# Three reorderings inside the sliding-window attention of a four-block kernel: PE, DVE and POOL each swap two steps

### What is the reference?

```python
def _layer(x, wqkv, qs, ksc, wo, lg, lb, w1, b1, w2, b2):      # N = 2048, D = 256, 8 heads of 64
    h = shift_token(x)
    q, k, v = split(h @ wqkv)                  # to heads
    q = l2norm(q) * qs
    k = l2norm(k) * ksc
    q, k = rotary_xpos(q, k)                   # t * cos * scale + rotate_half(t) * sin * scale
    o = local_attention(q, k, v)               # 16 windows of 128 queries, 256 keys each, masked softmax
    x = x + o @ wo
    ...                                        # shifted layernorm, w1, a * gelu(g), w2
    return x

x = x + jnp.tanh(g_xattn[0]) * _L0_xattn_ref(...)
x = x + jnp.tanh(g_ffn[0]) * _L0_ffn_ref(...)
x = x + jnp.tanh(g_xattn[1]) * _L1_xattn_ref(...)
x = x + jnp.tanh(g_ffn[1]) * _L1_ffn_ref(_layernorm(x), ...)   # two such layers
```

### Which lines change?

In each of the three instruction lists two neighbours trade places: on PE `apply(w, 0)` is issued ahead of `spread(w)`, on DVE `rotate(w + 2)` ahead of the splitting of weights, and on POOL `cross(w + 2)` ahead of `expand(w)`. No instruction, wait or buffer is added or taken away.

```diff
@@ -2063,8 +2063,8 @@
                     if inside(w):
                         for g in range(2):
                             turn_probs(w, g)
+                        apply(w, 0)
                         spread(w)
-                        apply(w, 0)
                         apply(w, 1)
 
@@ -2319,10 +2319,10 @@
                         straighten(w + 2)
                     if inside(w + 3):
                         sum_squares(w + 3)
+                    if inside(w + 2):
+                        rotate(w + 2)
                     if w in SPLIT_AT:
                         split_weights(SPLIT_AT.index(w))
-                    if inside(w + 2):
-                        rotate(w + 2)
                     if w == ST - 2:
@@ -2397,10 +2397,10 @@
                 split_input(3)
                 for w in range(ST + 1):
+                    if inside(w + 2):
+                        cross(w + 2)
                     if inside(w):
                         expand(w)
-                    if inside(w + 2):
-                        cross(w + 2)
                     if inside(w + 4):
```

### Where does the old version spend its time?

How to read it: one execution, slowest core, us unless ns; L and a number is a source line. 1 busy time by engine, 2 the same in 40 slices (tenths; PEclk the granted TensorE clock), 3 DMA queues, 4 the chain that set the end, 5 groups by cost and what they waited for, 6 DMA issues and landing times. The chain is left out here.

```text
span 3175.7 us, 70897 instructions
## 1 busy us (share of the span) xinstructions
PE 2944.6 (93%) x29314; PEld 1468.7 (46%) x29314; DVE 2212.8 (70%) x2700; ACT 1941.7 (61%) x2641; POOL 383.0 (12%) x483
## 2 busy tenths in 40 slices
PE   5999999999999999999999897899996997989988
PEld 3444444444444444444444555222224666556655
DVE  6888888887878888888878876100006886768866
ACT  5665655655656656656556523799993765247641
POOL 0000000000000000000000010200002773247710
PEclk8999999999999999999999989999998999999999
DMA  2000000000000000000000002211101000000000
GB/s 79 7 2 2 8 2 2 8 2 9 2 2 8 2 2 8 2 2 4 2 3 2 32 1 74 75 28 27 35 19 52 11 11 23 37 14 18 4 1 27
DMA packets 30033, 51.64 MB, mean 16 GB/s; under 512 B 6071, under 2 KB 22538, under 8 KB 28554
## 3 DMA queue, kind: packets, MB, share of 16 engines
q1 hardware_dynamic: 29706, 46.91, 4.7%
HBM read 41.04 MB, written 5.83 MB: 15 GB/s over the span
## 5 line engine op out<-in xcount | busy, mean ns | idle before, releaser
L734 ACT ACTIVATE a_probs<-PS 128x1024 f32<-128x1024 f32 x928 | 949.3, 1024 | 603.6 <-PE PS L489 601.2
L502 PE MATMUL PS<-a_probs,a_V 64*64 64x512 f32 x7424 | 980.7, 590 | 5.5 <-DVE a_heads_outT L915 5.0
L956 DVE TENSOR_TENSOR a_prob_sums<-a_prob_sums,a_probs 128x1024 f32<-128x1024 f32 x512 | 627.2, 1225 | 154.4 <-ACT a_probs L734 138.7
L953 DVE SCALAR_TENSOR_TENSOR a_prob_sums<-a_probs,a_valid,a_prob_sums 128x1024 f32<-128x1024 f32 x384 | 480.6, 1251 | 71.1 <-ACT a_probs L734 61.4
L489 PE MATMUL PS<-a_Q_hi,a_K_hi 64*64 64x512 f16 x3712 | 385.1, 381 | 5.0 <-ACT a_probs L734 4.2
L1772 ACT ACTIVATE c_probs<-PS 128x1024 f32<-128x1024 f32 (+1 forms) x416 | 382.9, 1080 | 8.4 <-PE PS L1691 6.6
L489 PE MATMUL PS<-a_Q_lo,a_K_hi 64*64 64x512 f16 x3712 | 385.1, 378 | 1.5 <-issue 1.4
L489 PE MATMUL PS<-a_Q_hi,a_K_lo 64*64 64x512 f16 x3712 | 382.5, 377 | 1.6 <-issue 1.6
L502 PEld LDWEIGHTS PS<-a_probs,a_V 64*64 64x64 f32 x7424 | 290.4, 133 | 166.0 <-issue 21.5
L489 PEld LDWEIGHTS PS<-a_Q_hi,a_K_hi 64*64 64x64 f16 x3712 | 118.8, 106 | 275.1 <-issue 269.8
L71 POOL TENSOR_TENSOR b_W_lo<-b_W1T,b_W_hi 128x256 f16<-128x256 f32 x8 | 8.1, 1046 | 1836.3 <-DVE b_W_hi L67 1836.3
(11 more groups left out here) (334 smaller groups left out, 4305.8 us busy)
## 6 DMA issues: line engine op xcount, KB each, us to landing
c_Qop<-q_part SPq DMA_DIRECT2D x96, 64.0 KB, 2.3
c_Kop<-k_part SPq DMA_DIRECT2D x96, 50.0 KB, 2.0
d_raw<-in_l1f_w_dram SPq DMA_DIRECT2D x18, 256.0 KB, 3.1
d_tables<-in_rotary_dram SPq DMA_DIRECT2D x2, 2048.0 KB, 11.3
X<-in_x_dram SPq DMA_DIRECT2D x2, 1024.0 KB, 9.9
out_dram<-X SPq DMA_DIRECT2D x4, 512.0 KB, 3.5
c_cT<-in_ctxT_dram SPq DMA_DIRECT2D x1, 1601.0 KB, 6.5
a_probs<-in_ctx_dram SPq DMA_DIRECT2D x3, 512.0 KB, 5.5
```

Of the source, the lines that this page charges most:

```text
L502: last = nc.tensor.matmul(m.PS[64 * h:64 * h + 64, PVB + g, :], V[e][rows, s, 64 * h:64 * h + 64], probs[n % 4][rows, h * BANK:(h + 1) * B ...
L734: nc.scalar.activation(probs[n % 4][:], m.PS[:, b0:b0 + 2, :].rearrange("p b c -> p (b c)"), ACT.Exp).then_inc(exped, 1)
L953: nc.vector.scalar_tensor_tensor(out=sums, in0=new, scalar=valid[:, s:s + 1], in1=sums, op0=ALU.mult, op1=ALU.add).then_inc(summed, 1)
L956: nc.vector.tensor_tensor(sums, sums, new, ALU.add).then_inc(summed, 1)
```

### What were the times without the change?

| | before |
|---|---|
| median of 3 runs | 3177.25 us |
| lowest, highest | 3174.36, 3177.46 us |
| the profiled execution | 3177.46 us, span 3175.7 us |
| PE busy | 2944.6 us (93%) |
| DVE busy | 2212.8 us (70%) |
| ACT busy | 1941.7 us (61%) |
| POOL busy | 383.0 us (12%) |
| mean granted clock of PE | 0.976 |

### What happened to the run time?

Change in run time: +0.90%.

The kernel after takes 3206.12 us (median of 4, 3200.94 to 3207.45) against 3176.44 us (3174.36 to 3177.46): ratio 1.0090, 95% interval 1.0079 to 1.0102, or about 29 us slower. The forecast was 3187 us with a range up to 3196. The direction was right, the size was not.

A forecast was written before the change was run, and what follows sets the result against it. The loop through PE was to set the pace: 14.08 + 0.5 = 14.6 us against 14.19, 0.4 us more in about 28 iterations, some 11 us over 3176.44 us, giving 3187 us, range 3178 to 3196.

The forecast's parts named there:

- Where the change acts: Claimed the change acts only in the two windowed attentions, 16 iterations each, one iteration taking 14.19 us.
- The relief for rotate: POOL and DVE: cross ends about 2.2 us earlier, rotate's 0.68 us wait goes; saves at most 0.11 us an iteration.
- a loop through PE of 14.08 us: Moved V, apply, next scores, masks and maxima, exponentials, ACT's moves; apply returns after 14.08 us where no weights are split.
- PE's swap costs about 0.4 us an iteration: Spread between apply's halves delays the next scores about 0.5 us: 14.6 against 14.19 us, some 11 us in 28 iterations.
- The wait for POOL: On PE: spread and scores wait if expand ends after apply's first half; named as making the cost more, without a size.
- the near coincidence: Cross and expand, 3.4 + 1.6 us from 2562.8, end at 2567.9, just when the first half of apply ends.
- DVE's swap: On DVE: rotate ahead of the weight split only places rotate in the gap opened by cross ending earlier; no cost given.

### Why was the prediction wrong in size and right in direction?

**Where the change acts: right.** The forecast placed everything in the two windowed attentions and read an iteration of 14.19 us. The iterations average 14.18 us before and 15.18 us after. From the first unit vectors (the normalized queries and keys) of a layer to its last addition to Z (the running sum) the two attentions take 28.9 us more than before, which is all of the 29 us.

**The relief for rotate is worth next to nothing: not contradicted, and not measured alone.** The forecast said that doing cross (POOL's half of the rotation) ahead of expand (its copy of the inverse softmax sums over the head columns) saves at most 0.11 us an iteration, since a loop through PE of 14.08 us lies just under the 14.19 us. The wait of rotate (DVE's sum of the two halves) for cross went from 0.68 us to 0.24 us idle, for which the trace names no releaser, and the kernel still became slower.

**PE's swap costs about 0.4 us an iteration: right for an iteration, too small for the kernel.** Before, spread (PE's four transposes of the expanded sums) fills a gap in which PE waits for V. Moved between the halves of apply it stands ahead of the next scores. With that swap alone an iteration took 14.61 us instead of 14.18; the forecast had 14.6. The kernel took 3190.42 us against 3172.02, 18.4 us more, where the forecast had 11 us. Of these, 13.3 us lie within the attentions; where the rest arises is open.

**The wait for POOL: the step that failed.** The forecast had named the danger, that expand, now behind cross, could end after the first half of apply. It set cross and expand at 3.4 + 1.6 us, their lengths in the old order, found that they would end just with that half, and put nothing in the sum. (Its end of 2567.9 is 2567.8 by its own terms, 6.25 us after the unit vectors began.) They took 3.70 + 1.74 us. Expand ended 6.68 us after the unit vectors began, the first half of apply 6.23 us after them, and PE stood 0.50 us waiting for expand. The cost was a second 0.57 us (15.18 - 14.61) in each iteration, and 15.6 us (28.9 - 13.3) in the two attentions. The forecast also took the near coincidence for harmless, although the wait closes a loop of its own: unit vectors, cross, expand, spread, second half of apply, scores, projection, mix (the output projection), addition to Z, unit vectors. That loop measured 15.14 us. Even with 3.4 + 1.6 us, 0.44 us less, it sums to 14.7 us, already over the 14.6 us.

**DVE's swap: taken for neutral, and not.** The forecast said that it only places rotate in the gap. It places rotate, which reads two SBUF operands, beside expand on POOL, and then expand takes longer. The first of expand's two pieces takes 0.40 us. Rotate starts 0.15 us into it, and the second piece ends 0.26 us after rotate. The timeline of the kernel after shows it, the first time for a window that ends behind the first piece, the second time with both:

```profile
2555.20 0.40 POOL L2367 COPY d_expanded<-d_inverse 128x256 f32<-128x256 f32 x1
```

```profile
2555.20 1.74 POOL L2367 COPY d_expanded<-d_inverse 128x256 f32<-128x256 f32 x2
2555.35 1.33 DVE L2274 TENSOR_TENSOR d_rotated<-d_straight,d_crossed 128x1024 f32<-128x1024 f32 x1 [0.24 <-issue]
```

0.40 us for one piece, 1.74 us for two. With one wait added, so that rotate starts only when expand is done, expand took 0.73 us and the kernel 3189.29 us, 14 us over the kernel before instead of 29. With DVE's swap alone put back, expand meets the split of weights, took 1.42 us, and the kernel was 21.5 us over. The Trainium skill's page "SBUF — State Buffer", section "SBUF: two separate sides", says that VectorE and GpSimd share a pair of ports as an exclusive lock, held for the whole instruction, when VectorE reads two SBUF operands and GpSimd reads SBUF. The traces agree: beside a reduction, which has one operand, cross took 2.78 us, beside straighten (DVE's half of the rotation, two operands) 3.70.

DVE's swap also costs where POOL keeps its old order. With PE's and DVE's swaps but POOL as before, an iteration took 15.05 us, with PE's swap alone 14.61 us: DVE then waits 1.61 us for cross and splits weights only behind that wait.

**Main cause.** The kernel after is slower for two reasons of about equal size. Spread stands between the halves of apply and so delays the next scores; that swap alone made the two attentions 13.3 us longer and the kernel 18.4 us slower. On top of it POOL does cross first and so delays expand, whose result PE needs before it can finish apply and score the next window; that is the other 15.6 us of the attentions, or 11.3 us (29.7 - 18.4) of the kernel's time. This second part is the one that the forecast left out. The delay is as long as it is because straighten and rotate on DVE hold POOL up. Two runs took the delay away in different ways, and both came back to about the cost of PE's swap alone. With one wait added, so that rotate keeps off expand, the kernel was 14.1 us over the kernel before. With expand moved up between the halves of cross it was 17.9 us over (3189.94 us).

The three swaps can't be priced one by one and added. With POOL's and DVE's swaps kept and PE's undone, all of apply waits for the late expand, and the kernel took 3255.48 us, 80.3 us over. So the same swap on PE costs 18 us where the two others are absent and saves about 50 us where they are present.

**What stays open.** The split into PE's swap (14.61 - 14.18 = 0.43 us an iteration) and the wait for POOL (0.57 us) holds for this order of adding them. POOL's swap was not run alone.

### What carries over to other kernels?

When a list of instructions is reordered, follow each moved instruction's consumer round until the chain meets itself, and sum that loop; a step whose input "comes just in time" is a new loop and not a coincidence without cost. Durations of GpSimd and of VectorE's two-operand instructions were not constants here (expand took 0.73 to 1.74 us): take them from a place in the trace where the neighbour on the other engine is the one they will have in the new order. Transposes that fill a wait are free, and the same ones behind that wait cost in each iteration: here 0.43 us of their 0.66 us.

### What did the runs show of the hardware?

- GpSimd and VectorE held each other up where the VectorE instruction had two SBUF operands. Four pieces of cross take 2.78 us beside a reduction and 3.70 us beside straighten's two instructions, which themselves grow from 1.48 us to 2.20 us. The timeline shows them end in turns, as if each waited for the whole instruction of the other: straighten's first instruction runs from 2551.78 to 2552.84, cross's second piece ends after it at 2553.43, straighten's second again after that at 2553.98.

```profile
2551.78 1.06 DVE L2252 TENSOR_TENSOR d_straight<-d_unit,d_tables 128x512 f32<-128x512 f32 x1
```

```profile
2552.76 1.22 DVE L2252 TENSOR_TENSOR d_straight<-d_unit,d_tables 128x512 f32<-128x512 f32 x1
```

- In the old order the same happened to expand: there it ran beside straighten, and its two pieces took 1.59 us instead of 0.73.
- A wait can cost more than its length. With all of apply behind expand, PE idled 2.32 us and then in most iterations ran at a granted clock of about 0.6, near the lower of its two levels (1.2 and 2.4 GHz). Spread and apply took 4.0 us together instead of 2.6, and these iterations came to some 17.6 us. Others, with the same idle time and a clock of 1.00 behind it, took 16.0 us.
